# Three graph-attention passes of a four-layer GNN kernel: edge rows scaled and summed in bursts

## The edit

Row work no longer goes by one row per turn. A table gives, for each of the 16 rows of a group, the turn in which it is scaled, summed and added, counted from the turn in which the group's weights are put (part 15 of its own chain). For L1 and L2a (`WIDE`) rows 0 to 10 are scaled in parts 15, 0, 1 and 2, rows 0 to 9 are summed by part 2 (row 10 in part 3), and rows 0 to 6 are added by part 2, all in front of line 1178 of the next group; the other rows follow one per second turn. For L2b and for the last group of every pass (`NARROW`) four rows are scaled, four summed and four added per turn, so that all scales stand in front of line 1178. In a turn DVE takes one scale and one add in alternation. ACT builds chunk 4g+2 before `fade_open` and `put_alphas` instead of after. In L3 the order stays as it was. The early blocks of the tail still follow the last 16 adds; the first batch of their scale factors is made after add 400 instead of after add 399.

```diff
--- before.py
+++ after.py
@@ -528,6 +528,23 @@
                 return "vector"
             return ("vector", "scalar", "vector", "pool")[k % 4]
 
+        WIDE = {"scale": (0, 0, 0, 0, 1, 1, 1, 2, 2, 2, 3, 5, 7, 9, 11, 13),
+                "sum": (1, 1, 1, 1, 2, 2, 2, 3, 3, 3, 4, 6, 8, 10, 12, 14),
+                "add": (2, 2, 2, 3, 3, 3, 3, 4, 4, 5, 6, 8, 10, 12, 14, 16)}
+        NARROW = {what: tuple(i // 4 + lag for i in range(GS)) for what, lag in (("scale", 0), ("sum", 1), ("add", 2))}
+        PACE = {"L1": WIDE, "L2a": WIDE, "L2b": NARROW}
+        ENDS = GS * (NG + 1) + GS + 8
+
+        def turn_of(stage, what, k):
+
+            g, i = divmod(k, GS)
+            return GS * (g + 2) - 1 + (NARROW if g == NG - 1 else PACE[stage])[what][i]
+
+        def due_at(stage, what, t):
+
+            first = max(0, t // GS - 4) * GS
+            return [k for k in range(first, min(STEPS, first + 5 * GS)) if turn_of(stage, what, k) == t]
+
         def scaled_rows(stage, who, k):
 
             return sum(helper(stage, i) == who for i in range(k + 1))
@@ -1324,7 +1341,15 @@
                     ins.then_inc(sum_added.sem, 1)
 
                 early_blocks = slots(0, EARLY, hops) if hops else None
-                for t in range(STEPS + SOFAR + 3):
+
+                def add_and_follow(k):
+                    add(k)
+                    if hops and k == SETTLED:
+                        scales(stage, 0)
+                    if hops and k >= SETTLED:
+                        next(early_blocks, None)
+
+                for t in range(ENDS):
                     g, q = divmod(t - GS, GS)
                     for early in (True, False):
                         if 0 <= g < NG:
@@ -1335,16 +1360,17 @@
                         if early and stage == "L3":
                             if 0 <= t - 3 < STEPS:
                                 dot(t - 3)
-                        elif early and 0 <= t - SOFAR < STEPS and helper(stage, t - SOFAR) == "vector":
-                            scale(t - SOFAR)
-                    k = t - SOFAR - 3
-                    if 0 <= k < STEPS:
-                        add(k)
-                        if hops and k == SETTLED - 1:
-                            scales(stage, 0)
-                        elif hops and k >= SETTLED:
-                            next(early_blocks, None)
+                        elif early:
+                            ready = [k for k in due_at(stage, "scale", t) if helper(stage, k) == "vector"]
+                            summed = due_at(stage, "add", t)
+                            for n in range(max(len(ready), len(summed))):
+                                if n < len(ready):
+                                    scale(ready[n])
+                                if n < len(summed):
+                                    add_and_follow(summed[n])
                     if stage == "L3":
+                        if 0 <= t - SOFAR - 3 < STEPS:
+                            add(t - SOFAR - 3)
                         residual(t)
                 if hops:
                     finish(early_blocks)
@@ -1807,7 +1833,7 @@
                         .then_inc(step_summed.sem, 1)
 
                 early_blocks = slots(0, EARLY, hops) if hops else None
-                for t in range(STEPS + SOFAR + 1):
+                for t in range(ENDS):
                     g, q = divmod(t - GS, GS)
                     if 0 <= g < NG:
                         turns(g, q)
@@ -1818,8 +1844,9 @@
                         for k in (() if q == 2 else (t - 3, t - 2) if q == 3 else (t - 2,)):
                             if 0 <= k < STEPS:
                                 pick(k)
-                    k = t - SOFAR - 1
-                    if 0 <= k < STEPS:
+                    for k in due_at(stage, "sum", t) if stage != "L3" else [t - SOFAR - 1]:
+                        if not 0 <= k < STEPS:
+                            continue
                         sum_step(k)
                         if hops and k >= SETTLED + behind:
                             next(early_blocks, None)
@@ -2043,10 +2070,10 @@
                 for g in range(NG):
                     spread_hots(stage, 4 * g)
                     spread_hots(stage, 4 * g + 1)
+                    spread_hots(stage, 4 * g + 2)
                     if g:
                         fade_open(stage, g)
                     put_alphas(stage, g)
-                    spread_hots(stage, 4 * g + 2)
                     spread_hots(stage, 4 * g + 3)
                     for k in range(GS * g, GS * (g + 1)):
                         if helper(stage, k) != "scalar":
```

## The program it belongs to

```
L1:  z = x W (4 heads of 64);  e = leaky_relu(es[src] + ed[dst]);  alpha = softmax of e over the edges of a dst
     out[n] = sum over edges with dst = n of alpha * z[src];            x = layernorm(x + out)
L2:  the same with self loops, first with 4 heads ("L2a"), then with 1 head of 64 ("L2b"), then a linear layer
L3:  q, k, v attention over the same edges, residual, layernorm, gelu feed-forward, layernorm
```

## Where the time went without the edit

| | us |
|---|---|
| median of 3 runs | 3142.63 |
| lowest and highest run | 3141.16, 3146.46 |
| span of the profiled execution | 3624.0 |
| POOL, busy in the span | 2222.1 (61%) |
| PE | 2348.2 (65%) |
| DVE | 1993.1 (55%) |
| ACT | 1393.5 (38%) |

### One profiled run, no edit

How to read it: one execution, slowest core, us unless ns; L and a number is a source line. 1 busy time by engine, 2 the same in 40 slices (tenths; PEclk the granted TensorE clock), 3 DMA queues, 4 the chain that set the end, 5 groups by cost and what they waited for, 6 DMA issues and landing times.

```text
span 3624.0 us, 45558 instructions
## 1 busy us (share of the span) xinstructions
PE 2348.2 (65%) x9551; PEld 1619.2 (45%) x9551; DVE 1993.1 (55%) x7394; ACT 1393.5 (38%) x3670; POOL 2222.1 (61%) x2445
## 2 busy tenths in 40 slices
PE   5555557836677763677776624445455578888888
PEld 2323334724344442344444424444444355656567
DVE  5554446536666674566666723333345356666677
ACT  3444544413333343333333413333343144444444
POOL 5666663566667657666766356666654366666636
PEclk8776667956766687666666755555555799999999
DMA  7655664234444423344444022222212255555511
GB/s 201 177 169 167 174 174 135 63 107 114 116 113 116 115 65 109 105 115 115 114 116 112 21 45 45 47 46 47 47 37 71 69 158 155 153 155 158 149 53 49
DMA packets 247934, 389.14 MB, mean 107 GB/s; under 512 B 58944, under 2 KB 161366, under 8 KB 247673
## 3 DMA queue, kind: packets, MB, share of 16 engines
q0 software_dynamic: 92032, 230.64, 24.4%
q1 hardware_dynamic: 155641, 155.59, 14.0%
HBM read 331.11 MB, written 54.91 MB: 107 GB/s over the span
## 4 chain that ended last, share of the span: by engine, by line
PE 44%; issue 20%; another core or an unknown queue 14%; DVE 13%; POOL 3%; ACT 2%; DVEq 2%; DMA 1%; SPq 0%; POOLq 0%; ACTq 0%
PE PS L1806 22%; PE PS L1727 6%; PE PS L1860 4%; PE PS L1698 4%; DVE ACC L1323 3%; POOL work L690 2%; DVE ACC L1090 1%; DVE work L1294 1%; PE PS L1900 1%; PE PS L1784 1%; PE PS L1843 1%; PE PS L1756 1%; DVEq L376 1%; DMA work<-in_x,srcTile 1%
## 5 line engine op out<-in xcount | busy, mean ns | idle before, releaser
L690 POOL DMA_INDIRECT work<-t_z,srcK x1248 | 1224.4, 981 | 614.1 <-issue 299.6
L1806 PE MATMUL PS<-work,M 128*128 128x260 f32 (+3 forms) x3328 | 1279.3, 505 | 470.8 <-issue 238.9
L1806 PEld LDWEIGHTS PS<-work,M 128*128 128x128 f32 x3328 | 744.2, 266 | 691.1 <-issue 486.0
L1323 DVE TENSOR_TENSOR ACC<-ACC,PS 128x260 f32 (+3 forms) x1614 | 588.1, 364 | 217.8 <-PE PS L1806 122.9
L2034 ACT ACTIVATE M<-iota,dloc 128x128 f32<-128x128 f32 x1248 | 396.9, 389 | 667.5 <-PE PS L1806 360.3
L690 POOL DMA_INDIRECT work<-t_x,srcK x416 | 394.3, 948 | 266.3 <-PE PS L1806 139.7
L690 POOL DMA_INDIRECT work<-in_x,srcTile x392 | 375.8, 959 | 210.6 <-issue 106.9
L1698 PE MATMUL PS<-work,M 128*128 x832 | 310.6, 515 | 252.1 <-issue 138.1
L1698 PEld LDWEIGHTS PS<-work,M 128*128 128x128 f32 x832 | 186.4, 249 | 370.2 <-issue 348.0
L1294 DVE TENSOR_TENSOR work<-work 128x256 f32<-128x256 f32 x800 | 328.7, 411 | 18.5 <-issue 11.7
L1756 PE MATMUL PS<-partsD,work 128*128 x1248 | 235.8, 197 | 143.0 <-DVE junk L1174 96.0
(11 more groups left out here) (267 smaller groups left out, 2918.9 us busy)
## 6 DMA issues: line engine op xcount, KB each, us to landing
work<-t_dhot SPq DMA_DIRECT2D x416, 128.0 KB
t_hot<-M SPq DMA_DIRECT2D x104, 256.0 KB
M<-t_hot SPq DMA_DIRECT2D x104, 256.0 KB
work<-t_z,srcK POOLq DMA_INDIRECT x1248
t_dhot<-work SPq DMA_DIRECT2D x104, 128.0 KB
work<-t_edge SPq DMA_DIRECT2D x104, 64.0 KB
work<-t_x,srcK POOLq DMA_INDIRECT x416
t_z<-Y SPq DMA_DIRECT2D x50, 130.0 KB, 1.9
```

What stands on the lines that cost most here:

```text
L690: pool.indirect_dma_start(out=slots[:, j, 0:width], out_offset=None, in_=table[:, :], in_offset=bass.IndirectOffsetOnAxis(ap=sources[:, k: ...
L1323: ins = vec.tensor_tensor(sums, sums, PS[k % SUMS[stage]][:, 0:cols], ALU.add)
L1806: mm(PS[k % n][:, 0:cols], M[:, k % (4 * G), :], slots_of[:, k % RING[stage], 0:cols], start=True, stop=True)\
```

## Measured

Faster: a run takes 0.59% less time than it did.

The changed kernel takes 3125.03 us (median of 4 runs, 3121.81 to 3125.99), the kernel before on the same chip 3143.76 (4 runs, 3141.16 to 3146.46): ratio 0.9941, 95% interval 0.9926 to 0.9956. That is 18.7 us less, where 9.6 were forecast.

The account below looks back on a forecast made before the run. POOL's gathers were taken to bound L1, L2a and L2b, with slack in the chain. Steady-group terms were 0; pass ends gave 6 us and ACT's rows 3.6, so 3142.6 - 9.6 = 3133 us, range 3080 to 3190.

Parts of the forecast that it names:

- What bounds: In timed runs POOL's gathers set the pace of L1, L2a and L2b, about 20 to 21 us a group.
- The 481 us: Excess of the profiled span, 3624.0 us, over the median run, 3142.63; most unexplained waits were taken to be that execution's.
- Steady groups: Middle of L1 and L2a: row operations move in front of line 1178, chain period 16.55 to 17.8 us, hidden, cost 0.
- The holes: L1 and L2a chain steps waiting for PE or ACT with no row to fill in: 1.3 us a group, ends 0 and 4.7.
- the cover: POOL's 20 to 21 us a group hides the longer chain in L1 and L2a; without it the cost is 68 us.
- Slots: Earlier free slots for POOL in L1, L2a, L2b: 0 taken, up to 188 us; as rival 3086 us, chance 0.15.
- ACT's chunk: ACT's third chunk in front of the weights: 0, as ACT is idle there; if late, up to 2.1 us a group.
- The ends: After each pass's last gather: chain 2 us shorter a pass, 6 in all, plus 3.6 from ACT's rows in L1 and L2a.
- Thin chains: Rival: holes make the chain in L1 and L2a longer than POOL's 16 gathers; 3175 us, chance 0.20.
- Nothing: Rival: the pass ends give nothing either, as block-by-block work behind them waits elsewhere; 3142 us, chance 0.22.
- The port: Rival: L2b scales back to back lock the DVE-GpSimd port, up to 4.2 us a group, 109 us; 3250 us, chance 0.03.
- Gathers at 1.45: Sign: in the changed profile gathers still come near 1.45 us apart in L1, L2a and L2b.

Follow-up runs that it names:

- e8: The changed kernel, unaltered, run again on another chip beside the kernel before: 3117.88 us, ratio 0.9952.
- e1: The kernel before with only ACT's third chunk moved in front of the weights: 3131.10 us, ratio 0.9994.
- e9: The changed kernel with bursts in groups 0 to 23 only, groups 24 and 25 one row a turn: 3117.19 us, ratio 0.9947.
- e0: The kernel before, no edit, profiled once more: 3133.53 us, span 3131.7.
- e2: The changed kernel with groups 0 to 23 of each pass one row a turn, bursts in the last two groups only: 3133.75 us, ratio 0.9998.
- e11: The kernel before with DVE's L1 and L2a rows scaled by one tensor_scalar, first head's weight only, not the reference's values: 3113.45 us, ratio 0.9936.

## Afterwards

### Why the prediction was right, point by point

*What bounds.* Right. The 481 us were not in the runs, and POOL's gathers set the pace of the three passes at 20.9, 20.5 and 20.0 us a group.

*Steady groups.* The holes were put at 1.3 us and a period of 17.8 (from 16.55). Measured by the period less DVE's wait for rows, it went from 18.4 to 18.85 in L1 and from 17.2 to 18.75 in L2a, so the holes are some 0.5 and 1.5 us. The periods are longer than the forecast's, and the cover is thinner: 1.8 us a group. It holds; cost 0 as forecast. What the step left out is DVE's effect on POOL: the order of the row scalings changes the length of a gather by 16 ns in L1. Over the pass that is 6.4 us in this profile and 6.6 in e8, and the forecast had no term for it. This is most of what the forecast lacked: 9.6 + 6.4 = 16.0 of the 18.7 us, and 16.2 beside the 15.8 of the other chip. The 2.7 us left are within the interval of the first comparison.

*Slots.* Right at 0: POOL's gap is 0.30 us before and after.

*ACT's chunk.* 0 in steady groups, right.

*The ends.* The forecast had 2 us a pass for the chain and 3.6 for ACT's rows, 9.6 in all; measured 9.6 between the two profiles, of which the chunk alone (e1) gives 4.7. That the sum fits so well is in part luck: by pass the forecast was 3.8, 3.8 and 2.0 us, and measured were 1.4, 4.8 and 3.4. The stretch from landed rows to weights shrank by 3.9 us in L1, not 2, but the moved rows included helpers' rows, and their wait held the landed operation back by 3.3 us. Also, the end bursts are not what pays: with one row a turn in the last two groups (e9) the ends are 8.0 us shorter all the same.

*Rivals.* Slots: excluded. Thin chains: the mechanism exists, its point was well placed (above 20.9 us), and the change stays 1.8 us a group away from it; four scalings a row crossed it. Nothing: excluded by the interval. The port: the prediction looked for such a wait in L2b, where bursts were new and gathers stayed at 946 to 948 ns, and priced it at 4.2 us a group. A wait of that kind was in L1, in the kernel before already, and the bursts lessened it. The Trainium skill's page "SBUF — State Buffer", section "SBUF: two separate sides", says that a DVE operation with two SBUF inputs and a GpSimd operation reading SBUF exclude each other. The gathers of L1 that end 0.82 us after a scaling agree with such a wait, and so does the fact that none waits for DVE's adds, which read one input from PSUM: with an add, and no scaling, 0.13 us behind the start the mean is 0.955 us in e0 (101 gathers) and 0.956 in e2 (83). The one-input scalings of e11 held gathers back too, and that rule with its two inputs doesn't cover them. That it is this port is not shown by any run here.

Of the signs named for the changed profile, the landed-to-weights stretch came out at 8.8 us (11 named), ACT's start at 1.95 (2 named) and PE's wait at 1.06 (1 named). Gathers at 1.45 did not hold, since that figure came from the disturbed trace. POOL's waits that end on the sums did not become fewer either (29.6 us in steady L1, 26.2 before): they lie inside the gap of 0.30 us that every gather has. Of the signs of a wrong forecast, DVE does wait for rows in the middle of a pass, but it did so before as well, and the time fell by 0.6%, not by over 1%.

### What to carry to other kernels

When a queue of gathers on POOL sets the pace, work on DVE that has slack is still not free: look at the length of the single gather (its minimum against its mean), and whether the long ones end at a fixed distance behind the end of some DVE operation. The order of the same operations can then shorten or lengthen the gathers, without any engine waiting in the profile. Rows scaled by helpers should not stand in a burst ahead of a chain's step; and before reading shares of a trace, hold its span against the timed runs.

### What the runs showed that I had not expected

- The length of a 128-row gather on POOL is 0.946 us with no row scaling beside it and up to 1.40 us beside one or two. Its mean in steady L1 was 955 to 1027 ns by nothing but the form and order of DVE's scalings; the last digits repeat within 3 ns for one order on three chips (983 to 986 in six profiles with bursts in L1).
- One row a turn in the changed code (e2, 1024 ns) is worse than in the kernel before (1002 ns), though each row is scaled and added in the same turn. What differs on DVE is that the add stands in front of the turn's later chain steps; ACT's earlier chunk differs too, but alone (e1) it left the gathers at 999 ns. In e2 a long gather (over 0.99 us) falls on places 3, 4, 5 and 7 of the group (counted from 0) in 86 to 95% of groups 3 to 23, so the phase between the two engines repeats. The place of the add was not tried by itself.
- The granted clock of L2a fell with the bursts, from 0.77 to 0.67, and was 0.74 with bursts in L1 alone. PE's sums in bursts did not hold the faster of the two clocks there. It cost nothing, since PE is not the bound. The section "HAM oscillation — how this bites in real kernels" of the Trainium skill's page "TensorE: Matmul & The Clock Gate", which the prediction weighed, would have it rise; the trace disagrees.
- An execution under the profiler took 481 us (15%) longer than the runs, with PE's results seen late by DVE; the second profile of the same kernel did not.
